# Shared-expert tiles regrouped around the routed stage (6 ahead, 19 behind) and their late bias products issued three at a time on partition quarters

## The chip, the cores and the metric

The kernel runs on one core of one Trainium2 chip. The metric is device time in microseconds (us) of one execution. The kernel before takes 478.26 us, the median of three runs (477.75, 478.26 and 478.81). The engines are named as in the profile: PE is TensorE, DVE is VectorE, ACT is ScalarE, POOL is GpSimd, SP is SyncE, which here only issues transfers.

## The reference

Input is `x` (32 batches, 100 tokens, 256 numbers; 3200 tokens in all) and a context of 361 rows of 192 numbers a batch. All is float32.

```python
x = x + xattn(layernorm(x), ctx_768, ...)          # one head, softmax over the 361 context rows
h = layernorm(x)
shared = gelu(h @ ws1 + bs1) @ ws2 + bs2           # one expert for all tokens, 256 -> 256 -> 256
aff    = softmax(h @ Wr + br)                      # 31 experts
gates  = the 3 largest of aff in each token, at their experts
routed = sum over e of gates[:, e] * (gelu(h @ We1[e] + Be1[e]) @ We2[e] + Be2[e])
out    = x + shared + routed + h
```

## The kernel before, in words

The 3200 tokens are 25 tiles of 128. The kernel has three stages, written out by hand, one instruction stream an engine, with semaphores between them.

**Attention stage.** One step a batch (`step(i)` on every engine), with the layernorms, the router and the slot numbers of the routing beside it. POOL scatters each normalised token tile three times into expert order in memory (`expert_rows_in`, L552). The rows `h`, transposed, stay in the buffer `tok`.

**Shared expert.** Each of the 25 token tiles also goes through the shared expert. On PE, `up_shared` (L1187) is four float32 products of 128x128x128, and `down_shared` is two products of 128x128x256 (L1196) and a third one for the biases (L1197). That one multiplies the transposed gates, in `gates_t`, by `b2_all`. `gates_t[:, t // 4, :]` holds the gates of four token tiles, each on 32 of the 128 partitions; `b2_all[:, t % 4, :]` holds the 32 rows of biases on the partitions of tile t and zeros on the other 96. ACT applies the gelu (L685), and DVE adds the result to `base`, the running output (L865 ahead of the routed stage, L1030 behind it). In the profile each float32 product shows as two records of PE, so that L1187 stands there with x8 a tile, L1196 with x4 and L1197 with x2.

The constant `S_E` says how many of these tiles are done ahead of the routed stage: 8. They fill PE between the end of attention and the moment at which the first routed tile can be loaded. The other 17, `late_tiles`, follow behind it.

**Routed stage.** 105 tiles (`NT`) of 128 gathered rows. SP loads each one (L443) once all scatters have landed and the table of the tiles' experts is made. PE works in the order transposes of tile t+2 (L1270), up products of t+1 (L1281), down products of t (L1292). ACT copies the transposes to `xtt` (L716) and applies the gelu. ACT also scales one tile of `base` every second routed tile (`scale_base`, L676), and in steps 22 to 29 of the attention stage the first `S_E` of them. DVE fetches weights (L978), makes the gates, and scales the result into `y_sb` (L986), which POOL scatters to `routed_rows` (L567).

**Tail.** When the last scatter has landed, SP loads `routed_rows` by the groups of `GROUPS` into places that the expert weights held (L459). DVE adds the three rows of each token, one instruction for each of the three over a whole group (L1037), and behind each group of late tiles adds the shared result of each of its tiles from a PSUM bank (L1030, `add_late`). SP then stores the group (L467). Late shared tile k uses bank `last_ps[k % 6]`; from the seventh on, PE first waits until DVE has read that bank (`shared_added`).

```python
GROUPS = [(8, 11), (0, 1), (11, 14), (1, 3), (14, 17), (3, 5), (17, 20), (5, 7), (20, 23), (7, 8), (23, 25)]
```

The work is so ordered at the start of the routed stage on PE (L1300 to L1305):

```python
            transposes(At(0, 0, W))
            transposes(At(0, 1, W))
            up_product(At(0, 0, W))
            early(S_E - 1)
```

Of the kernel before, what the change touches and what calls it, by code (L numbers as in the profile page):

```python
# [21 lines left out]
P = 128  # L22
B, LQ, LK = 32, 100, 361
D1, D2, E = 256, 192, 256
NE, TOP = 31, 3
# [6 lines left out]
KT = [P, P, LK - 2 * P]  # L32
TOKENS = B * LQ
TILES = TOKENS // P
S_E = 8
CAP = TOKENS + P
ROUTED_TILES = (TOKENS * TOP - NE) // P + NE
LIST_END = TOKENS + NE * CAP
# [15 lines left out]
XS = 6  # L54
# [53 lines left out]
FIRST = [(P * t) // LQ for t in range(TILES)]  # L108
LAST = [min(B - 1, (P * t + P - 1) // LQ) for t in range(TILES)]
EARLY1, EARLY2 = 24, 18  # L110
GROUPS = [(8, 11), (0, 1), (11, 14), (1, 3), (14, 17), (3, 5), (17, 20), (5, 7), (20, 23), (7, 8), (23, 25)]


def starts(i):
# [19 lines left out]
def program(nc, x, ctx_t, cols, rows, wqt, wkt, wvt, wo, bo, w1, be1, w2, b2, wr, br, out):  # L134
# [8 lines left out]
    with stack:  # L143
# [12 lines left out]
        NT = ROUTED_TILES  # L156
        W = XS
        w1_all = sb("w1_all", [P, NE + 1, 2 * INTER])
        w2_all = sb("w2_all", [P, NE + 1, 2 * D1])

        tok = sb("tok", [P, 2, TOKENS])
        b1_all = sb("b1_all", [P, NE + 1, 2])
        b2_all = sb("b2_all", [P, 4, D1])
        ident = sb("ident", [P, P])
        ones, tri = sb("ones", [P, P], BF16), sb("tri", [P, P], BF16)
        gates_all = sb("gates_all", [P, 28, NE + 1])
        gates_t = sb("gates_t", [P, 7, P])
# [49 lines left out]
        first = w1b_all.rearrange("p s n -> p (s n)")  # L217
# [17 lines left out]


        xt = ring(XS, "xt", [P, ROW])
        places = [tok[:, k // 4, D1 * (k % 4):D1 * (k % 4 + 1)] for k in range(8)]
        y_sb, xtt = places[0:XS], places[XS:8]
        h_sb = xt[0:SLOTS]  # L240
        up = two("up", [P, 2 * P])
        w1b = [w1b_all[:, k, :] for k in range(2)]
# [22 lines left out]
        last_ps = [bank[k][:, 0:D1] for k in (4, 5, 6, 7, 1, 0)]  # L265
# [37 lines left out]
        shared_added, sum_made, final_out = sems("shared_added", "sum_made", "final_out")  # L303
# [3 lines left out]
        LATE = 21  # L307
# [7 lines left out]

        late_tiles = [t for lo, hi in GROUPS if lo >= S_E for t in range(lo, hi)]

# [259 lines left out]
        def _(act):  # L577
# [114 lines left out]
            for i in STEPS:  # L692
# [4 lines left out]
                if SHIFT_STEP + 2 <= i < SHIFT_STEP + 2 + S_E:  # L697
                    t = i - SHIFT_STEP - 2
# [3 lines left out]
                if i == B + 1:  # L702
                    gelu_shared(0)
                    gelu_shared(1)
            for u in range(2, S_E):
                gelu_shared(u)
                if u == 7:
                    act.wait_ge(gates_transposed, 7)
                    act.activation(gates_t[:, 4:7, :].rearrange("p g q -> p (g q)"), bank[7][:, 0:3 * P],
                                   ACT.Copy).then_inc(gates_t_copied, 1)  # L710
# [20 lines left out]
            t = At(0, NT - 1, W)  # L731
# [312 lines left out]
        def _(pe):  # L1044
# [27 lines left out]
            for a in range(2):  # L1072
                for c in range(2):
                    mm = pe.matmul(bank[7][:, a * 256:a * 256 + D2 + 1], wqt_s[:, c, a * P:a * P + P], wk_aug[:, c, :],
                                   start=(c == 0), stop=(c == 1))
# [3 lines left out]
            for c in range(2):  # L1079
                mm = pe.matmul(bank[4][0:D2C, 9:10], wk_aug[:, c, P:D2 + 1], uq[:, c:c + 1], start=(c == 0), stop=(c == 1))  # L1080
# [4 lines left out]
            for c in range(2):  # L1085
                mm = pe.matmul(bank[5][0:D2C, D1:2 * D1], wv_aug[:, c, P:D2 + 1], wo_s[:, c, :], start=(c == 0), stop=(c == 1))
# [104 lines left out]
            def down_shared(u, t, to):  # L1191
                s = u % 2
                pe.wait_ge(act_made, u + 1)
                pe.wait_ge(gates_t_copied, 1 if t < 16 else 2)
                for m in range(2):
                    pe.matmul(to, up[s][:, m * P:m * P + P], w2_all[:, NE, m * D1:(m + 1) * D1], start=(m == 0), stop=False)  # L1196
                pe.matmul(to, gates_t[:, t // 4, :], b2_all[:, t % 4, :], start=False, stop=True)\  # L1197
                  .then_inc(down_made, 1)
# [13 lines left out]
            for i in STEPS:  # L1212
# [5 lines left out]
                if i == 0:  # L1218
                    for a in range(2):
                        for c in range(2):  # L1220
                            mm = pe.matmul(bank[7][:, a * 256:a * 256 + RQ], wo_s[:, c, a * P:a * P + P], wv_aug[:, c, :],
                                           start=(c == 0), stop=(c == 1))
# [41 lines left out]
            def transposes(t):  # L1264
                s, sx = t.slot(2), t.slot(XS)
                pe.wait_ge(tile_in[sx], t.turn(XS, 1) * 16)
                if t.has(2):
                    pe.wait_ge(tile_t_copied, t.count(-1))
                for c in range(2):
                    mm = pe.transpose(tile_ps[s][:, c * P:c * P + P], xt[sx][:, c * P:c * P + P], ident[:, :])  # L1270
                mm.then_inc(tile_transposed, 1)
# [13 lines left out]
            def down_product(t):  # L1285
                s = t.slot(2)
                e = bass.ds(table_entry(pe, t, 0, NE - 1), 1)
                pe.wait_ge(act_made, t.count(S_E + 1))
                pe.wait_ge(y_made, t.count(S_E - 1))
                for m in range(2):  # L1290
                    w = w2_all[:, e, m * D1:(m + 1) * D1].rearrange("p o n -> p (o n)")
                    mm = pe.matmul(down_ps[s], up[s][:, m * P:m * P + P], w, start=(m == 0), stop=(m == 1))  # L1292
                mm.then_inc(down_made, 1)
# [4 lines left out]
                down_product(t)  # L1298

            transposes(At(0, 0, W))  # L1300
            transposes(At(0, 1, W))
            up_product(At(0, 0, W))
            early(S_E - 1)
# [3 lines left out]
            down_product(At(0, NT - 2, W))  # L1307
            up_shared(S_E + NT, late_tiles[0])
            down_product(At(0, NT - 1, W))
            for k, t in enumerate(late_tiles):  # L1310
                u = S_E + NT + k
                if k + 1 < len(late_tiles):
                    up_shared(u + 1, late_tiles[k + 1])
                if k in (4, 5):
                    pe.wait_ge(y_made, S_E + NT - 5 + k)
                if k >= 6:
                    pe.wait_ge(shared_added, k - 5)
                down_shared(u, t, last_ps[k % 6])


# [46 lines left out]
```

## Time and profile before

| | |
|---|---|
| median of three runs | 478.26 us |
| the profiled execution's own time | 478.4 us |
| its span, first to last instruction | 476.7 us |
| PE busy | 453.9 us, 95% |
| DVE busy | 374.1 us, 78% |
| ACT busy | 261.6 us, 55% |
| POOL busy | 240.2 us, 50% |
| mean granted clock of PE | 0.991 of full rate |
| attention stage, with the slots and the table | 0 to about 220 us |
| routed stage on PE | about 222 to 433 us |
| tail | 433 to 476.7 us |

Busy time is an average over the three stages. What a change in one of them is worth is read from the chain of waits there. The chain of waits lists, for the work that ended last, what released it, step by step; its durations are parts of the path. In the timeline a record's duration is from its start to its end, and records of PE overlap, so that two starts tell PE's pace better than a duration.

### The profile page before, as it was taken

The page shows a single profiled execution, that of the slowest core. Times are in us where ns is not written, and L with a number is a line of the kernel's source. Part 1 is how long each engine was busy: PE and PEld are TensorE (multiplying, and loading weights), DVE is VectorE, ACT ScalarE, POOL GpSimd, SP SyncE. Part 2 cuts the span into 40 slices and gives each one's busy share as a digit, 9 for nine tenths or more (in the row PEclk, how much of TensorE's full clock was granted, in tenths as well). Part 3 has the DMA queues.
Part 4 walks back from the last instruction along what each step waited for, and adds up shares of the span by engine and source line. Part 5 has one row for each costly group of instructions (what it writes and reads, how often), then busy time and mean ns, then how long its engine had stood idle before and what let it go on. Part 6 is the DMA issues. An engine that isn't in the chain of part 4 may idle for free.

```text
span 476.7 us, 13393 instructions
## 1 busy us (share of the span) xinstructions
PE 453.9 (95%) x3168; PEld 400.5 (84%) x3168; DVE 374.1 (78%) x1622; ACT 261.6 (55%) x873; POOL 240.2 (50%) x322
## 2 busy tenths in 40 slices
PE   8899999999999999889999999999999999999993
PEld 8687877777777777678999999999999999999993
DVE  4979999999999997784777777777767777772897
ACT  1556757676767766563666665555555555553220
POOL 4222667758585857671456556444444444443000
PEclk9999999999999999989999999999999999999997
DMA  8574666768554614673566666544444444433996
GB/s 240 133 230 155 200 219 208 231 211 253 156 185 139 187 37 167 222 282 94 151 193 199 193 192 200 158 141 139 137 141 136 141 137 138 137 115 116 406 399 226
DMA packets 53452, 87.51 MB, mean 184 GB/s; under 512 B 7969, under 2 KB 31650, under 8 KB 53378
## 3 DMA queue, kind: packets, MB, share of 16 engines
q1 hardware_dynamic: 43170, 60.69, 42.6%
q0 software_dynamic: 9168, 25.49, 14.1%
q10 hardware_dynamic: 1040, 0.48, 0.6%
q8 instruction: 29, 0.48, 0.4%
q14 instruction: 45, 0.37, 0.3%
HBM read 55.02 MB, written 31.61 MB: 182 GB/s over the span
## 4 chain that ended last, share of the span: by engine, by line
PE 60%; DVE 23%; POOL 4%; issue 4%; DMA 3%; ACT 1%; SPq 0%; DVEq 0%; POOLq 0%; ACTq 0%
PE bank L1281 20%; PE bank L1292 19%; DVE base L1037 5%; PE bank L1270 5%; DVE w_all L794 3%; POOL expert_rows_in L552 2%; DVE w1b_all L746 2%; PE bank L1117 2%; PE bank L1116 2%; PE bank L1168 2%; PE bank L1128 2%; PE bank L1169 1%; DVE base L1030 1%; DMA w_all<-routed_rows 1%; DVE negmax L768 1%
## 5 line engine op out<-in xcount | busy, mean ns | idle before, releaser
L567 POOL DMA_INDIRECT routed_rows<-tok,token x105 | 101.5, 967 | 107.6 <-DVE tok L986 95.6
L685 ACT ACTIVATE up<-bank,b_all 128x128 f32<-128x128 f32 x260 | 81.1, 363 | 97.7 <-PE bank L1281 64.2
L1281 PE MATMUL bank<-tok,w1b_all 128*128 128x128 f32 x840 | 111.0, 275 | 0.0
L1292 PE MATMUL bank<-w_all,up 128*128 x420 | 108.1, 380 | 0.0
L1281 PEld LDWEIGHTS bank<-tok,w1b_all 128*128 128x128 f32 x840 | 102.1, 192 | 0.1
L986 DVE TENSOR_SCALAR tok<-bank,gate,inverse 128x256 f32<-128x256 f32 x105 | 57.0, 543 | 51.1 <-PE bank L1292 50.8
L552 POOL DMA_INDIRECT expert_rows_in<-xt,slot x75 | 74.2, 989 | 21.2 <-issue 20.6
L1292 PEld LDWEIGHTS bank<-w_all,up 128*128 128x128 f32 x420 | 71.8, 191 | 5.4
L716 ACT ACTIVATE tok<-bank 128x256 f32<-128x256 f32 x105 | 40.2, 383 | 32.4 <-PE bank L1270 31.8
L978 DVE COPY w1b_all<-w_all 128x512 f32 x105 | 44.9, 428 | 3.8 <-issue 1.7
L1270 PE MATMUL bank<-ident,xt 128*128 128x128 f32 x210 | 40.1, 273 | 0.5 <-DMA xt<-expert_rows_in 0.5
L1270 PEld LDWEIGHTS bank<-ident,xt 128*128 128x128 f32 x210 | 29.5, 141 | 11.1 <-DMA xt<-expert_rows_in 0.7
L526 POOL TENSOR_TENSOR w1b_all<-w1b_all,mhalf 128x5 f32<-128x5 f32 (+1 forms) x32 | 36.4, 1139 | 2.5
L524 POOL TENSOR_TENSOR w1b_all<-w1b_all,eps_cols 128x5 f32<-128x5 f32 (+1 forms) x32 | 8.0, 250 | 56.8 <-DVE w1b_all L849 56.5
L1128 PEld LDWEIGHTS bank<-w_all 128*128 128x128 f32 (+1 forms) x192 | 26.3, 191 | 8.8 <-ACT w_all L611 1.8
L1037 DVE TENSOR_TENSOR base<-base,w_all 128x768 f32<-128x768 f32 (+2 forms) x33 | 24.7, 762 | 9.8 <-DMA w_all<-routed_rows 9.0
L794 DVE TENSOR_SCALAR w_all<-w_all,w1b_all 128x192 f32<-128x192 f32 x96 | 31.2, 380 | 0.7 <-POOL w1b_all L526 0.6
L746 DVE BATCH_NORM_STATS2 w1b_all<-w_all 128x6 f32<-128x192 f32 x96 | 27.8, 345 | 0.0
L1196 PE MATMUL bank<-w_all,up 128*128 128x256 f32 x100 | 26.5, 389 | 1.1 <-ACT up L685 0.7
L1187 PEld LDWEIGHTS bank<-tok,w_all 128*128 128x128 f32 x200 | 26.4, 196 | 1.1
L1187 PE MATMUL bank<-tok,w_all 128*128 128x128 f32 x200 | 27.1, 281 | 0.0
L1128 PE MATMUL bank<-w_all 128*128 128x100 f32 (+1 forms) x192 | 26.0, 271 | 0.8 <-ACT w_all L611 0.8
(206 smaller groups left out, 904.6 us busy)
## 6 DMA issues: line engine op xcount, KB each, us to landing
xt<-expert_rows_in SPq DMA_DIRECT2D x105, 133.0 KB
w_all<-in_w SPq DMA_DIRECT2D x44, 256.0 KB, 4.6
w_all<-in_ctx SPq DMA_DIRECT2D x32, 288.0 KB, 3.3
w_all<-routed_rows SPq DMA_DIRECT2D x5, 1152.0 KB, 13.3
base<-in_x SPq DMA_DIRECT2D x25, 128.0 KB, 3.4
w_all<-routed_rows SPq DMA_DIRECT2D x4, 768.0 KB, 14.5
expert_rows_in<-pad_rows SPq DMA_DIRECT2D x21, 133.0 KB, 2.6
w_all<-in_w SPq DMA_DIRECT2D x2, 1280.0 KB
```

What stands on the lines that cost most here:

```text
L552: pool.indirect_dma_start(xs, bass.IndirectOffsetOnAxis(ap=slot[s4][:, k:k + 1], axis=0), h_sb[s4][:, :], None).then_inc(scattered[s4], 16)
L567: pool.indirect_dma_start(routed_rows, bass.IndirectOffsetOnAxis(ap=token[sx][:, 0:1], axis=0), y_sb[sx], None).then_inc(put[sx], 16)
L685: ins = act.activation(up[s][:, m * P:m * P + P], up_ps[s][:, m * P:m * P + P], ACT.Gelu, bias=b1_all[:, e, m:m + 1].rearrange("p o n -> p ...
L794: ins = dve.tensor_scalar(z[s4][:, k, 0:D2], c_sb[s4][:, k, :], st(i - 1)[:, k, 0:1], st(i - 1)[:, k, 3:4], ALU.subtract, ALU.mult)
L978: dve.tensor_copy(w1b[n.slot(2)][:, :], w1_all[:, bass.ds(e, 1), :].rearrange("p o n -> p (o n)"))\
L986: dve.tensor_scalar(y_sb[sx], down_ps[s], gate[s][:, 0:1], inverse[s][:, 0:1], ALU.mult, ALU.mult).then_inc(y_made, 1)
L1037: dve.tensor_tensor(base[:, lo:hi, :], base[:, lo:hi, :], rows_at(lo, hi)[:, :, k, :], ALU.add).then_inc(sum_made, 1)
L1128: mm = pe.matmul(mix_ps, z[s4][0:KT[k], k, 0:P], probs_t[s][0:KT[k], k, :], start=(k == 0), stop=(k == 2))
L1187: mm = pe.matmul(up_ps[s][:, m * P:m * P + P], w1_all[:, NE, c * INTER + m * P:c * INTER + m * P + P], tok[:, c, cut(t)], start=(c == 0), ...
L1270: mm = pe.transpose(tile_ps[s][:, c * P:c * P + P], xt[sx][:, c * P:c * P + P], ident[:, :])
L1281: mm = pe.matmul(up_ps[s][:, m * P:m * P + P], w[:, c * INTER + m * P:c * INTER + m * P + P], xtt[s][:, c * P:c * P + P], start=(c == 0), ...
L1292: mm = pe.matmul(down_ps[s], up[s][:, m * P:m * P + P], w, start=(m == 0), stop=(m == 1))
```

## The change

Five things are altered.

1. `S_E` goes from 8 to 6. Tiles 6 and 7 leave the part of PE's, ACT's and DVE's order ahead of the routed stage and are the first two late tiles. The last three blocks of `gates_t` are copied behind the gelu of tile 5. Two of the eight `scale_base` calls in the attention stage move into the routed stage.
2. `GROUPS` has twelve groups, five of three tiles, three of two and four of one. Before there were eleven: five of three, four of two and two of one.
3. The late bias product takes only the 32 partitions of its tile's quarter, comes ahead of the two down products and starts the accumulation. Those of three late tiles (`BATCH`) are issued in a row, on three quarters and three banks. The waits for the banks of all three stand ahead of the first.
4. PE waits for the DVE steps that make the table (`late_steps`) ahead of the transposes of routed tile 1.
5. `y_sb` takes the places of token tiles 0 to 5 in `tok`, and `xtt` lies in `gates_all`.

```diff
-S_E = 8
+S_E = 6
-GROUPS = [(8, 11), (0, 1), (11, 14), (1, 3), (14, 17), (3, 5), (17, 20), (5, 7), (20, 23), (7, 8), (23, 25)]
+GROUPS = [(6, 9), (0, 1), (9, 12), (1, 2), (12, 15), (2, 3), (15, 18), (3, 4), (18, 20), (4, 6), (20, 23), (23, 25)]
+BATCH = 3
...
-        places = [tok[:, k // 4, D1 * (k % 4):D1 * (k % 4 + 1)] for k in range(8)]
-        y_sb, xtt = places[0:XS], places[XS:8]
+        y_sb = [tok[:, k // 3, D1 * (k % 3):D1 * (k % 3 + 1)] for k in range(XS)]
+        xtt = [gates_all.rearrange("p k e -> p (k e)")[:, 128 + D1 * k:128 + D1 * (k + 1)] for k in range(2)]
...
-                if u == 7:
+                if u == S_E - 1:
                     act.wait_ge(gates_transposed, 7)
...
             transposes(At(0, 0, W))
+            pe.wait_ge(late_steps, LATE)
             transposes(At(0, 1, W))
...
+            def late_biases(first):
+
+                lot = late_tiles[first:first + BATCH]
+                for k, t in enumerate(lot, first):
+                    if k in (4, 5):
+                        pe.wait_ge(y_made, S_E + NT - 5 + k)
+                    if k >= 6:
+                        pe.wait_ge(shared_added, k - 5)
+                for k, t in enumerate(lot, first):
+                    q = 32 * (t % 4)
+                    pe.matmul(last_ps[k % 6], gates_t[q:q + NE + 1, t // 4, :], b2_all[q:q + NE + 1, t % 4, :], start=True, stop=False)
+
             for k, t in enumerate(late_tiles):
                 u = S_E + NT + k
+                s = u % 2
                 if k + 1 < len(late_tiles):
                     up_shared(u + 1, late_tiles[k + 1])
-                if k in (4, 5):
-                    pe.wait_ge(y_made, S_E + NT - 5 + k)
-                if k >= 6:
-                    pe.wait_ge(shared_added, k - 5)
-                down_shared(u, t, last_ps[k % 6])
+                if k % BATCH == 0:
+                    late_biases(k)
+                pe.wait_ge(act_made, u + 1)
+                for m in range(2):
+                    mm = pe.matmul(last_ps[k % 6], up[s][:, m * P:m * P + P], w2_all[:, NE, m * D1:(m + 1) * D1], start=False, stop=(m == 1))
+                mm.then_inc(down_made, 1)
```

The line numbers of the kernel after are one or two higher. On PE, between the transposes of the last gates (`bank<-ident,gates_all`) and the first routed tiles (`bank<-ident,xt`), stood before:

```order
L1197 MATMUL bank<-b_all,gates_t 128x256
L1209 MATMUL bank<-ident,gates_all 128x128 x3
L1187 MATMUL bank<-tok,w_all 128x128 x4
L1196 MATMUL bank<-w_all,up 128x256 x2
L1197 MATMUL bank<-b_all,gates_t 128x256
L1187 MATMUL bank<-tok,w_all 128x128 x4
L1196 MATMUL bank<-w_all,up 128x256 x2
L1197 MATMUL bank<-b_all,gates_t 128x256
L1270 MATMUL bank<-ident,xt 128x128 x4
```

And stands now, on PE at the same place:

```order
L1198 MATMUL bank<-b_all,gates_t 128x256
L1210 MATMUL bank<-ident,gates_all 128x128 x3
L1271 MATMUL bank<-ident,xt 128x128 x4
L1282 MATMUL bank<-gates_all,w1b_all 128x128 x4
L1197 MATMUL bank<-w_all,up 128x256 x2
```

Two shared tiles, of seven products each, have left this place, and nothing stands between the gates' transposes and the first routed tile.

On PE behind the routed stage, three late tiles in a row, before:

```order
L1187 MATMUL bank<-tok,w_all 128x128 x4
L1196 MATMUL bank<-w_all,up 128x256 x2
L1197 MATMUL bank<-b_all,gates_t 128x256
L1187 MATMUL bank<-tok,w_all 128x128 x4
L1196 MATMUL bank<-w_all,up 128x256 x2
L1197 MATMUL bank<-b_all,gates_t 128x256
```

And now (L1322 is the bias product, L1333 the two down products):

```order
L1188 MATMUL bank<-tok,w_all 128x128 x4
L1322 MATMUL bank<-b_all,gates_t 128x256 x3
L1333 MATMUL bank<-w_all,up 128x256 x2
L1188 MATMUL bank<-tok,w_all 128x128 x4
L1333 MATMUL bank<-w_all,up 128x256 x2
L1188 MATMUL bank<-tok,w_all 128x128 x4
L1333 MATMUL bank<-w_all,up 128x256 x2
```

The bias products of three tiles now stand in front of the first tile's down products.

On DVE, the adds of the tail from the group (11, 14) on, before (128x768 is an add of routed rows over three tiles, 128x512 over two, 128x256 from `w_all` over one; from `bank` it is the add of a shared result):

```order
L1037 TENSOR_TENSOR base<-base,w_all 128x768 x3
L1030 TENSOR_TENSOR base<-base,bank 128x256 x3
L1037 TENSOR_TENSOR base<-base,w_all 128x512 x3
L1037 TENSOR_TENSOR base<-base,w_all 128x768 x3
L1030 TENSOR_TENSOR base<-base,bank 128x256 x3
```

And now, on DVE from the group (15, 18) to the group (4, 6):

```order
L1038 TENSOR_TENSOR base<-base,w_all 128x768 x3
L1031 TENSOR_TENSOR base<-base,bank 128x256 x3
L1038 TENSOR_TENSOR base<-base,w_all 128x256 x3
L1038 TENSOR_TENSOR base<-base,w_all 128x512 x3
L1031 TENSOR_TENSOR base<-base,bank 128x256 x2
L1038 TENSOR_TENSOR base<-base,w_all 128x512 x3
```

The groups of tiles without a late shared result are smaller and more, and a late group of two, (18, 20), is new.

## Rows read from the trace of the kernel before

**Rows 1.** From the page: busy time of the engines, the chain by engine.

```profile
PE 453.9 (95%) x3168; PEld 400.5 (84%) x3168; DVE 374.1 (78%) x1622; ACT 261.6 (55%) x873; POOL 240.2 (50%) x322
PE 60%; DVE 23%; POOL 4%; issue 4%; DMA 3%; ACT 1%; SPq 0%; DVEq 0%; POOLq 0%; ACTq 0%
```

**Rows 2.** Chain of waits into the routed stage: start, us on the path, what.

```profile
214.52 0.96 POOL expert_rows_in L552
...
215.79 3.08 DMA expert_rows_in<-xt,slot
...
219.90 0.37 SPq L443
...
221.04 2.12 DMA xt<-expert_rows_in
...
223.20 0.44 PE bank L1270 x2
```

**Rows 3.** Timeline of PE there: start, us, line; in brackets idle before, releaser.

```profile
217.66 0.49 PE L1209 MATMUL bank<-ident,gates_all 128*128 128x128 f32 x3
217.99 1.06 PE L1187 MATMUL bank<-tok,w_all 128*128 128x128 f32 x8
...
222.36 0.38 PE L1270 MATMUL bank<-ident,xt 128*128 128x128 f32 x2
223.20 0.44 PE L1270 MATMUL bank<-ident,xt 128*128 128x128 f32 x2 [0.46 <-DMA xt<-expert_rows_in]
```

**Rows 4.** Stretches: us, busy of each engine, then PE's granted clock, DMA share, GB/s.

```profile
209.00:210.00 1.00, 1.00 (x6) 1.00 (x6) 0.93 (x7) 0.98 (x2) 0.69 (x2) 0.50 0.35 132
...
212.00:213.00 1.00, 1.00 (x5) 0.83 (x5) 0.90 (x6) 0.00 (x0) 0.95 (x1) 0.80 1.04 402
...
471.00:472.00 1.00, 0.00 (x0) 0.00 (x0) 0.96 (x3) 0.00 (x0) 0.00 (x0) 0.91 1.02 348
```

**Rows 5.** Timeline of PE, from the last small products of attention on.

```profile
208.84 1.91 PE L1187 MATMUL bank<-tok,w_all 128*128 128x128 f32 x8
211.17 1.71 PE L1196 MATMUL bank<-w_all,up 128*128 128x256 f32 x4 [0.43 <-issue]
```

**Rows 6.** Chain of waits from the end of the routed stage to the end.

```profile
433.09 0.55 DVE tok L986
...
437.05 5.50 DMA w_all<-routed_rows
...
442.64 0.97 DVE base L1037
...
473.33 0.42 DVE base L1030
```

**Rows 7.** Groups of instructions from 437 to 477 us: busy us, mean ns, idle before.

```profile
L1037 DVE TENSOR_TENSOR base<-base,w_all 128x512 f32<-128x512 f32 x12 | 8.3, 689 | 0.3
L1030 DVE TENSOR_TENSOR base<-base,bank 128x256 f32<-128x256 f32 x17 | 6.2, 415 | 0.2
L1037 DVE TENSOR_TENSOR base<-base,w_all 128x256 f32<-128x256 f32 x6 | 2.5, 422 | 0.1
```

**Rows 8.** Timeline of PE in the tail, its first and its last late tile.

```profile
432.89 1.05 PE L1187 MATMUL bank<-tok,w_all 128*128 128x128 f32 x8
433.78 1.03 PE L1196 MATMUL bank<-w_all,up 128*128 128x256 f32 x4
434.64 0.59 PE L1197 MATMUL bank<-b_all,gates_t 128*128 128x256 f32 x2
435.07 1.05 PE L1187 MATMUL bank<-tok,w_all 128*128 128x128 f32 x8
...
468.76 0.59 PE L1197 MATMUL bank<-b_all,gates_t 128*128 128x256 f32 x2
```

**Rows 9.** DMA issue of the fifth load of the tail, at about 439.3 us: count, KB, us to landing.

```profile
w_all<-routed_rows SPq DMA_DIRECT2D x1, 1152.0 KB, 13.3
```

**Rows 10.** Line L676 from 170 to 181 us: ns min/median/max, first and last start.

```profile
L676 ACT ACTIVATE base<-base,shift x2: 586/590/593, 174.0 to 179.7; 128x256 f32<-128x256 f32 x2
```

## The prediction

> **What bounds the kernel now.** I read the page first: PE is busy 95% of the span and has 60% of the chain, DVE 23% [rows 1]. That is a mean over three stages. The edits touch only the joints between them, so the chain of waits at both joints decides.
>
> At the first joint, the start of the routed stage, the chain doesn't run over PE. It runs over POOL's scatters, the last issued at 215.79 us and landed 3.08 us later, over SP's loads of the routed tiles, the first issued at 219.90, and over the load of tile 1, issued at 221.04 and landed 2.12 later, at 223.16. PE then starts the transposes of tile 1 at 223.20 [rows 2]. The timeline of PE shows what the two shared tiles there are: at 217.99 the products of tile 6 begin, and PE reaches the transposes of routed tile 0 at 222.36 [rows 3]. With the same 2.12 us the load of tile 0 lands at 219.90 + 2.12 = 222.02. The two tiles fill, almost to the tenth, a wait for a transfer. PE even waits another 0.46 us for tile 1 [rows 3].
>
> From 223.2 to 433 us PE has no wait and is the bound. At the second joint the chain leaves PE for good: the last scaling on DVE at 433.09, scatters, the load of the first group from 437.05 to 442.55, and then DVE adds without a pause, from 442.64 to the last one at 473.33 [rows 6]. Over the adds of one and two tiles and the shared results DVE was idle 0.6 us in all [rows 7]. PE has finished its last late tile at 468.76 + 0.59 = 469.35 [rows 8], and DVE picks that tile up only some 4.4 us later, with the second half of the row at 473.33 [rows 6]. So the tail's end is DVE's, and PE has slack in it.
>
> **The change part by part.**
>
> *Two shared tiles fewer ahead of the routed stage.* They take 222.36 − 217.99 = 4.4 us of PE [rows 3], but the load of tile 0 lands at 222.02 and that of tile 1 at 223.16 as before: scatters, table and SP's order are not altered. Routed tile 0 can start 0.3 us earlier, and the up products behind tile 1's transposes no earlier. Gain on the path: 0. PE instead has nothing to do from 217.66 + 0.49 = 218.15 to 222.02, that is 3.9 us.
>
> *What the idle stretch does to PE's clock.* Twice in this trace the granted clock fell from 2.4 to 1.2 GHz (1.00 to 0.50): at 209, after 2 us in which PE had only a few small products, and in the slice 471 to 472, after PE had stopped at 469.35, some 2.5 us before [rows 4, 8]. An idle stretch of 3.9 us is longer than that one, so I expect a fall here. Its price, by the first case: eight products of L1187 took 1.91 us and four of L1196 1.71 us, against 1.06 and 1.03 at full rate [rows 5, 8 and 3], together 1.5 us more. By another way: steady work began again at 208.84, the slice 212 to 213 reads 0.80, so full rate was back at 212.4, 3.6 us later. Here work begins with the transposes at 222.0 and the path starts at 223.2, so the path has 222.0 + 3.6 − 223.2 = 2.4 us at half rate and loses 1.2; if only the work from 223.2 on counts, it loses 3.6 / 2 = 1.8. I take 1.5. The bounds are 0 (no fall) and 3.0 (two such stretches). What is behind it on PE is the routed stage without any slack, so all of it arrives at the end.
>
> *The added wait for the table's steps* (`late_steps`): its last step on DVE is the copy behind the gates' transposes of 217.66 [rows 3], done by 219; PE stands ahead of tile 1, whose data lands at 223.16. It costs 0, and would cost only what passes 223.2. The moved buffers cost 0: same shapes, same engines, and no transfer more.
>
> *ACT.* Two calls of `scale_base` leave the attention stage (the ones at 174.0 and 179.7, 0.59 us each [rows 10]) and go to the routed stage, where ACT is off the chain (1% of it [rows 1]). If each stood on the path they would give 1.2 us. I take 0: from 178 us on PE runs the chain there, with ACT in it only for copies and exponentials. Bound: −1.2 to 0.
>
> *DVE in the tail.* Two more adds of shared results: 6.2 us / 17 = 0.36 us each [rows 7], +0.7. Of the adds of routed rows, one group of two tiles becomes two groups of one: −3 x 0.689 + 6 x 0.422 = +0.5 [rows 7]. The elements are the same, and the excess is the fixed part of three more instructions. Sum +1.2 at these durations; neighbours overlap by some hundredths (three shared adds stand in 1.0 to 1.08 us), so I take +1.1, between 0.9 and 1.3. Nothing covers it, since DVE had no pause.
>
> *Loads of the tail.* The first two groups have three tiles and one as before, so DVE starts as before, relative to the end of the routed stage. The fifth load landed at 439.3 + 13.3 = 452.6 with 12 tiles in all [rows 9]; now 11 tiles are in by the fifth. DVE wants it at 442.64 + 2 x 4.0 (three adds of 1.0 and three of 0.36) + 2 x 1.26 = 453.2. At most one more issue on SP stands before the stores. I take 0; bound +0.6.
>
> *Bias products in threes.* On PE, up products take 433.78 − 432.89 = 0.89 us a tile, down 0.86, bias 0.43 [rows 8]: 2.18 a tile. No product on a quarter of the partitions is in this trace, so three of them cost between 0.43 (side by side) and 1.29 us (one after the other). Around each lot PE may have to run empty twice; a pair of records lasts 0.59 against a pace of 0.43 [rows 8], so I count 2 x 0.16. PE then needs 5.25 + 0.32 + 0.43 = 6.0 us for three tiles, or 6.9. From 433.78 six lots and one tile end at 433.78 + 36.0 + 1.5 = 471.3; the third lot waits for DVE's first group (446.6, PE is there at 445.8), so 472.1. DVE asks for the last tile at 473.7 + 1.1 = 474.8. What the batching saves is therefore off the path: 0. With 6.9 a lot, PE ends at 476.7, and DVE waits 1.9. Between the ends I take side by side, since PE already overlaps the records of neighbours; and a PE that is faster by nothing still misses by less than 2 us.
>
> The page of the Trainium skill "TensorEngine Tiling (Array Packing)", section "Tiling Modes", Key Properties, states that tiles of the array run weight loads and products in parallel, and also that a change of tiling mode drains TensorE, which speaks against seven short excursions into it. No row here shows either. By the first rule a lot saves 0.86 us, by the second it gives back what the drains cost; the sum is the same under both as long as a lot stays under 6.6 us.
>
> **Sum.** 478.4 (own time of the profiled execution) + 1.5 (clock) + 1.1 (DVE) + 0 + 0 = 481.0. The profiled execution is 0.1 above the median of 478.26, so **480.9 us**.
>
> **The rivals.**
>
> *The clock stays at full rate.* The idle stretch ends before anything falls. For it: the clock's mean over the whole execution is 0.991, so that short waits of PE elsewhere have not lowered it. Against: the tail, where 2.5 us were enough [rows 4]. Time: 478.3 + 1.1 = 479.4.
>
> *The bias products run one after the other, with drains.* Place: the last lots of the tail, where DVE waits for the last two banks. Time: 480.9 + 1.9 = 482.8. It decides from 6.6 us a lot on.
>
> *Not slower: the routed stage starts earlier.* One mechanism: the data of the first routed tiles is there before 222 us, because the steps ahead of it (ACT's two scalings, and what PE does between 205 and 218 us) get quicker and with them POOL's nine scatters. It decides if the last scatter is issued before 215.8. If PE were free to start at 218.15, the gain would be 4.2 us and no clock would be lost: 478.3 + 1.1 − 4.2 = 475.2. By ACT alone, −1.2 at most: 478.3 + 1.5 + 1.1 − 1.2 = 479.7. For it: PE's 95%. Against: POOL issued scatters back to back, and the chain goes over them [rows 2].
>
> *The change doesn't shorten PE's work in the tail because banks are waited for in threes.* Lots 3 to 6 stand on adds that DVE made 0 to 5 us earlier by the same count; only the third waits, 0.8 us, off the path. Priced above.
>
> **How the numbers follow.** Forecast 0.60 (own range 480.2 to 482.4), full clock 0.13, serial bias products 0.12, ACT's part with −1.2 0.07, early start 0.08. A measurement here can tell 0.2%, about 1 us, from no change; that is below 477.3, or above 479.2. Full clock at 479.4 is half on either side of that. ACT's case at 479.7 is two thirds above it. Slower: 0.60 + 0.07 + 0.12 + 0.04, about 0.82, which I lower to 0.80, since both prices rest on one stretch each; same 0.06 + 0.03 and that difference, 0.12; faster 0.08. The range for 8 in 10 runs from the full-clock case, with the lower bound of DVE's term (0.9) and 0.3 of spread, to the serial case: 478.9 to 482.9.
>
> **What would show it.** Right, if PE has a gap of 3 to 4 us ahead of the first routed transposes, the clock reads 0.50 in the slices behind it, up products of routed tile 0 start at about 223.5 and last nearly 2 us, the routed stage is as long as before otherwise, and DVE's adds last 32.5 us without a pause. The bias step is right if the three of a lot start close together and DVE never waits for PE. Wrong, if the first routed products start before 222 us, if the clock reads 1.00 throughout, or if DVE waits for L1333 at the end.

## The result, and the profile after

The kernel after takes 483.03 us (median of four runs, 481.91 to 485.89), against 478.53 us of the kernel before beside it (four runs, 477.75 to 478.87). The ratio is 1.0077, with a 95% interval of 1.0043 to 1.0112: slower by 3.7 us, where the two medians differ by 4.5. On another chip, with six runs of it and 23 of the kernel before (experiment 4), the ratio was 1.0065 (1.0043 to 1.0087). The profiled execution is the shortest of the four, 481.91 us with a span of 480.2, 3.5 us over the span before. The ratios carry the argument; absolute times differ by 1 to 2 us between chips.

The page, its busy times and its chain, against [rows 1]:

```profile
PE 454.6 (95%) x3168; PEld 398.4 (83%) x3168; DVE 374.5 (78%) x1625; ACT 262.3 (55%) x873; POOL 240.2 (50%) x322
PE 59%; DVE 26%; issue 4%; POOL 3%; DMA 2%; ACT 1%; SPq 0%; DVEq 0%; POOLq 0%; ACTq 0%
```

PE is as busy as before, 454.6 us against 453.9. The chain has moved from PE and POOL towards DVE: the tail is longer.

PE's timeline at the start of the routed stage (start, duration, line; idle before in brackets), which answers to [rows 3]:

```profile
219.47 0.49 PE L1210 MATMUL bank<-ident,gates_all 128*128 128x128 f32 x3
222.18 0.41 PE L1271 MATMUL bank<-ident,xt 128*128 128x128 f32 x2 [2.22 <-DMA xt<-expert_rows_in]
223.41 0.66 PE L1271 MATMUL bank<-ident,xt 128*128 128x128 f32 x2 [0.82 <-DMA xt<-expert_rows_in]
223.86 1.92 PE L1282 MATMUL bank<-gates_all,w1b_all 128*128 128x128 f32 x8
225.57 1.50 PE L1197 MATMUL bank<-w_all,up 128*128 128x256 f32 x4
...
227.56 1.06 PE L1282 MATMUL bank<-gates_all,w1b_all 128*128 128x128 f32 x8
```

The first routed tile starts no earlier than before (222.18 against 222.36, tile 1 at 223.41 against 223.20), and its up products take 1.92 us. The second tile's up products start at 227.56; before they started at 225.89:

```profile
225.89 1.06 PE L1281 MATMUL bank<-tok,w1b_all 128*128 128x128 f32 x8
```

The stretches of the same profile have the granted clock in the third column from the right, as in [rows 4]:

```profile
222.00:223.00 1.00, 0.41 (x2) 0.20 (x2) 0.90 (x3) 0.33 (x1) 0.00 (x0) 1.00 0.54 136
223.00:224.00 1.00, 0.59 (x3) 0.62 (x4) 0.00 (x1) 0.06 (x1) 0.00 (x0) 0.56 0.52 135
224.00:225.00 1.00, 1.00 (x7) 1.00 (x6) 0.00 (x0) 0.39 (x1) 0.00 (x0) 0.50 0.48 136
226.00:227.00 1.00, 1.00 (x5) 0.86 (x4) 0.00 (x0) 0.55 (x2) 0.00 (x0) 0.74 0.24 84
```

The clock fell to 1.2 GHz just as the data of the second routed tile came (landed at 223.27, see below).

The chain of waits into the routed stage, against [rows 2]:

```profile
216.88 0.45 PE bank L1198 x2
217.35 0.42 DVE base L866
...
219.02 0.47 SPq L332
...
221.13 2.14 DMA xt<-expert_rows_in
```

It no longer runs over POOL's scatters. It runs over PE's early shared tiles, which a low clock from 209 to 216 us had slowed, over the add of an early tile on DVE, the table and SP's reading of it. The time hardly changes by that, since the first load was issued at 219.99, against 219.90 before. The chains of experiments 3 and 4, the other profiles with 6 ahead and no filling products, run over the same instructions.

The chain of waits around the tail, against [rows 6]:

```profile
434.74 0.56 DVE tok L987
...
438.70 5.35 DMA w_all<-routed_rows
...
444.14 0.97 DVE base L1038
...
476.08 0.42 DVE base L1031
```

The 3.5 us of the two spans divide as follows. The last routed scaling is 1.65 us later (434.74 against 433.09), and the tail's first add 1.50 (444.14 against 442.64). DVE's adds last from 444.14 to 476.83 = 32.69 us against 442.64 to 474.08 = 31.44: +1.25. The ends are those of the last two adds, after and before:

```profile
476.08 0.75 DVE L1031 TENSOR_TENSOR base<-base,bank 128x256 f32<-128x256 f32 x2
```

```profile
473.33 0.75 DVE L1030 TENSOR_TENSOR base<-base,bank 128x256 f32<-128x256 f32 x2
```

The rest, 3.5 − 1.5 − 1.25 = 0.75 us, lies behind the last add, in the last store. DMA of the last 3.6 us of the kernel after:

```profile
q1 hardware_dynamic: 272, 0.26, 21.5%
q14 instruction: 1, 0.01, 1.0%
...
out<-base SPq DMA_DIRECT2D x1, 256.0 KB, 2.9
```

And of the same stretch of the kernel before, from 473.1 us on:

```profile
q1 hardware_dynamic: 272, 0.26, 21.4%
...
out<-base SPq DMA_DIRECT2D x1, 256.0 KB, 2.1
```

The same 272 packets took 0.8 us longer to land, and one packet of queue q14, an instruction fetch, ran among them. The kernel before has that packet too, but behind its last instruction. From its end at 476.7 on:

```profile
q14 instruction: 1, 0.01, 0.8%
```

### The profile page after: what moved, and what is told of

Read it like the earlier page. It is cut to its first block, busy times and chain, and to the rows that moved or that the text cites. A ratio compares the mean times of both kernels' runs of the same rounds, so it can differ in the third digit from the quotient of the medians.

```text
span 480.2 us, 13383 instructions
## 1 busy us (share of the span) xinstructions
PE 454.6 (95%) x3168; PEld 398.4 (83%) x3168; DVE 374.5 (78%) x1625; ACT 262.3 (55%) x873; POOL 240.2 (50%) x322
## 4 chain that ended last, share of the span: by engine, by line
PE 59%; DVE 26%; issue 4%; POOL 3%; DMA 2%; ACT 1%; SPq 0%; DVEq 0%; POOLq 0%; ACTq 0%
PE bank L1282 20%; PE bank L1293 19%; DVE base L1038 5%; PE bank L1271 5%; DVE w_all L795 3%; DVE w1b_all L747 2%; PE bank L1118 2%; PE bank L1117 2%; PE bank L1169 1%; PE bank L1197 1%; DVE base L1031 1%; PE bank L1129 1%; POOL expert_rows_in L553 1%; DVE negmax L769 1%; PE bank L1170 1%
## 5 line engine op out<-in xcount | busy, mean ns | idle before, releaser
L1282 PE MATMUL bank<-gates_all,w1b_all 128*128 128x128 f32 x840 | 111.8, 276 | 0.0
L1282 PEld LDWEIGHTS bank<-gates_all,w1b_all 128*128 128x128 f32 x840 | 103.0, 193 | 0.1
L717 ACT ACTIVATE gates_all<-bank 128x256 f32<-128x256 f32 x105 | 40.2, 383 | 34.2 <-PE bank L1271 34.2
L795 DVE TENSOR_SCALAR w_all<-w_all,w1b_all 128x192 f32<-128x192 f32 x96 | 31.4, 383 | 0.5 <-POOL w1b_all L527 0.5
L1061 PE MATMUL bank<-ident,w_all 128*128 128x128 f32 (+1 forms) x96 | 22.6, 272 | 3.6 <-DVE w_all L795 3.5
```

The lines of the kernel that those rows point to most:

```text
L795: ins = dve.tensor_scalar(z[s4][:, k, 0:D2], c_sb[s4][:, k, :], st(i - 1)[:, k, 0:1], st(i - 1)[:, k, 3:4], ALU.subtract, ALU.mult)
L1282: mm = pe.matmul(up_ps[s][:, m * P:m * P + P], w[:, c * INTER + m * P:c * INTER + m * P + P], xtt[s][:, c * P:c * P + P], start=(c == 0), ...
```

## Experiments

Each is compared with the kernel before on the same chip. "6 ahead" is the kernel after, "8 ahead" the kernel before, each with the edit named. "Filling products" multiply the identity into a bank that nobody reads.

### 1. Six ahead, PE kept busy in the gap

```diff
+            for k in range(14):
+                pe.matmul(bank[6][:, 0:P], ident[:, :], ident[:, :], start=True, stop=True)
             pe.wait_ge(table_made, 1)
```

> The kernel after, with 14 products of the identity into a bank that nobody reads (0.22 us each, 3.1 us in all) in PE's gap ahead of the first routed transposes. My theory (the gap costs PE's clock, and the routed stage begins at 1.2 GHz): the clock reads 1.00 in the slices behind 222 us, eight products of the first routed tile take 1.06 instead of 1.92 us, and of the 4.5 us lost only the longer DVE tail (1.1 to 1.3) and up to 0.8 at the last store are left: 479.6 to 480.4, with runs as close together as those of the kernel before. Rival (the time is lost elsewhere: last store, moved buffers, waits in threes): 482 to 483 as the kernel after.

Measured: ratio 1.0026 (1.0007 to 1.0045), median 480.76. The kernel after beside it (experiment 4) had 1.0065, so that 0.39%, or 1.9 us, is gone. PE's timeline and a stretch of this kernel:

```profile
219.35 3.29 PE L1262 MATMUL bank<-ident 128*128 128x128 f32 x28
222.48 0.75 PE L1273 MATMUL bank<-ident,xt 128*128 128x128 f32 x4
223.38 1.16 PE L1284 MATMUL bank<-gates_all,w1b_all 128*128 128x128 f32 x8 [0.15 <-ACT gates_all L717]
```

```profile
223.00:224.00 1.00, 0.85 (x7) 0.62 (x6) 0.00 (x0) 0.71 (x2) 0.00 (x0) 1.00 0.43 118
```

Eight products take 1.16 us and not 1.92, the clock reads 1.00, and the second tile's up products start at 225.89, where they did before. The rival, that the time is lost elsewhere, falls for this part. That the two starts agree to the hundredth is in part chance, because the chain of this profile runs over the filling products and not over a load:

```profile
219.52 3.13 PE bank L1262 x28
```

They end at 222.65, and PE goes on without a wait for data. With them PE has only 4.4 − 3.1 = 1.3 us less to do there than in the kernel before. What was expected of the spread didn't come: the runs lie between 479.87 and 483.09, no closer than those of the kernel before on this chip. The cause of that stays open. Experiment 11 names one for 8 ahead, but experiment 12, the same remedy with 6 ahead, isn't faster than experiment 10.

### 2. Eight ahead, with the batching alone

The last loop of PE is that of the kernel after; `S_E` and `GROUPS` are those before.

> The kernel before with the bias products in threes alone (8 shared tiles ahead, the old groups). My theory (PE has over 4 us of slack in the tail, so what it saves or loses there is hidden): 478.5, no change within 0.2%, while PE's last late product ends 2 to 2.5 us earlier than 469.35. Rival (the batching itself costs, by drains or by waits for three banks): 479 to 480.

Measured: 1.0002 (0.9983 to 1.0020), no change. Its span was 478.0, with the routed stage's end on DVE at 434.57, 1.48 later than before, so that the times of the two profiles have to be shifted by that. PE's end of the tail:

```profile
466.40 0.70 PE L1321 MATMUL bank<-b_all,gates_t 32*128 32x256 f32 x4
467.03 1.99 PE L1332 MATMUL bank<-w_all,up 128*128 128x256 f32 x8
```

PE ends at 469.02 − 1.48 = 467.5, 1.8 us earlier than before (469.35), less than the 2 to 2.5 expected, and nothing of it arrives.

### 3. Six ahead, without the batching

> The kernel after without the batching: bias products one by one, over all 128 partitions, behind the down products. PE then needs 2.19 us a late tile and ends its 19 tiles at about 475.4 us on the clock of the profile after, while DVE asks for the last at 476.4. My theory: as the kernel after, within 0.3 us. Rival (with 19 late tiles PE becomes the bound of the tail and the batching is what prevents it): 1 us or more slower than the kernel after, and DVE waits for PE in the last groups.

Measured: 1.0081 (1.0057 to 1.0105) against 1.0065 (1.0043 to 1.0087) with the batching: the intervals overlap widely, and the difference of 0.8 us is not told from none. The timelines of PE and DVE:

```profile
475.03 0.59 PE L1198 MATMUL bank<-b_all,gates_t 128*128 128x256 f32 x2
```

```profile
474.10 2.14 DVE L1038 TENSOR_TENSOR base<-base,w_all 128x512 f32<-128x512 f32 x3
476.27 0.75 DVE L1031 TENSOR_TENSOR base<-base,bank 128x256 f32<-128x256 f32 x2
```

PE is done at 475.62 and DVE begins the last two shared adds at 476.27. DVE never waits for PE. That 19 late tiles need the batching is not so, though by 0.6 to 1 us only.

### 4. The kernel after again

> The kernel after once more, on the same chip as the others: 482 to 484 if the result stands, with a spread of 2 to 4 us between runs. If that spread comes from where the clock's changes fall, the runs with the lower mean clock are the longer ones.

Measured: 1.0065 (1.0043 to 1.0087), median 482.47, 481.76 to 483.20. The result stands. The spread was 1.4 us and not 2 to 4, and five of the six runs had a mean clock of 0.984 or 0.985, the sixth 0.989 without being the fastest, so that within these six the mean clock doesn't order the times. In its profile the first up products again took 1.92 us.

### 5 and 6. What stands ahead of the last store

Experiment 5 exchanges (20, 23) and (4, 6) in experiment 1's `GROUPS`; experiment 6 puts (7, 8) ahead of (20, 23) in those before.

> The kernel of the first experiment (6 tiles ahead, PE kept warm) with the groups (20, 23) and (4, 6) exchanged, so that a store of two tiles and not one of three stands ahead of the last. In all kernels with 6 tiles ahead the last store took 2.5 to 3.2 us to land, with 8 ahead 2.1, though it is the same 256 KB. Theory (the store ahead of it, larger and nearer, delays the last): 2.1 us to landing and 0.5 to 0.8 us less than the first experiment, about 480.2 where that had 480.8. Rival (it has another cause, such as the number of stores): 2.5 us or more, no change.

> The converse: the kernel before with (7, 8) moved ahead of (20, 23), so that the store of three tiles stands directly ahead of the last, as in the kernel after. Theory of the store ahead: the last one takes 2.5 us or more, and the time grows by 0.5 to 0.8 us, 0.15%. Rival: 2.1 us, no change.

Measured: 1.0021 (1.0005 to 1.0037) for experiment 5, and its last store took 3.2 us with the store of two tiles ahead of it; 1.0014 (0.9995 to 1.0033) for experiment 6, and its last took 2.1 with the three tiles ahead. The theory of the store ahead falls with both. Over the ten profiles up to experiment 8 the difference was the instruction fetch: in the last 3.6 us of all five kernels with twelve groups there was a packet of q14, and the last store took 2.9 to 3.2 us; in all five with eleven groups there was none, and it took 2.1 or 2.2.

Experiment 6's profile showed something more. It belongs to a run of 480.09 us, and its PE was late:

```profile
210.94 2.05 PE L1196 MATMUL bank<-w_all,up 128*128 128x256 f32 x4 [1.20 <-issue]
...
213.63 1.92 PE L1187 MATMUL bank<-tok,w_all 128*128 128x128 f32 x8
...
224.24 0.60 PE L1270 MATMUL bank<-ident,xt 128*128 128x128 f32 x4
```

After the fall at 209 the clock stayed low until 216, not 212.4 as in [rows 4]. PE reached the first routed tile at 224.24, when both tiles' data had come, and not at 222.36. So the order with 8 ahead is not just in time in every execution. In this one the shared tiles made the routed stage late, and the chain there runs over PE from 208.5 to 223.8 us with no transfer in it.

### 7 and 8. POOL makes the adds of the groups without a late result

```diff
+            for n_mine, g in enumerate(ours):
+                lo, hi = GROUPS[g]
+                pool.wait_ge(rows_in[g], 16)
+                for k in range(TOP):
...
+                    pool.tensor_tensor(base[:, lo:hi, :], base[:, lo:hi, :], rows_at(lo, hi)[:, :, k, :], ALU.add).then_inc(pool_summed, 1)
```

> The kernel before with POOL, idle in the tail, making the adds of the groups without a late shared result (4 groups, 8 tiles, 12 instructions, some 8 us on DVE). Theory (the tail's end is DVE's): DVE is 8 us freer, and the end comes nearer to what binds next, PE's last late tile at 469.35 or the last load at 465.1 with its group's 2.8 us of adds: 3 to 4.5 us faster, 474 to 475.5, and DVE now waits for PE or for loads. Rival (POOL's adds over 128x512 take several us each, or slow DVE's own, as both work on SBUF): no gain, or slower.

> The same with the bias products in threes. Theory: once DVE no longer ends the tail, PE's late tiles do, and what the batching takes from them (0.45 us a lot, some 2.5 us) shows at last: 0.5 to 2 us less than the same kernel without. Rival (the transfers, 13 MB at 400 GB/s, end it): no difference between the two.

Measured: 0.9993 (0.9974 to 1.0012) and, with the batching, 1.0010 (0.9992 to 1.0027). No gain that can be measured, and the rival has it. Groups of instructions in the tail of experiment 7 (busy us, mean ns, idle before):

```profile
L1048 DVE TENSOR_TENSOR base<-base,w_all 128x768 f32<-128x768 f32 x15 | 20.1, 1343 | 10.4 <-DMA w_all<-routed_rows 10.1
L584 POOL TENSOR_TENSOR base<-base,w_all 128x512 f32<-128x512 f32 x9 | 16.3, 1818 | 2.7 <-DMA w_all<-routed_rows 2.2
...
L1040 DVE TENSOR_TENSOR base<-base,bank 128x256 f32<-128x256 f32 x17 | 6.2, 417 | 0.2
```

DVE's adds of three tiles went from 956 ns to 1343 on average, some to 1.92 us, twice the time, while those that read a PSUM bank stayed at 417. POOL's took 1.8 us over two tiles against 0.69 on DVE. The groups without a late result are five with fifteen adds, and not the four with twelve of the expectation. So DVE was freed of 9 x 0.689 + 6 x 0.422 = 8.7 us, and 15 x 0.39 = 5.8 of them were given back. Another 1.24 us went into a wait for the load of the third late group, which DVE now reached before its data. DVE's adds last 30.1 us instead of 31.4; a gain of that size, 0.28%, lies at the edge of the interval.

### 9 and 10. What brings the fetch into the last store

> The kernel before with eight empty instructions on SP ahead of its store loop, nothing else. In all five profiles of kernels with 6 tiles ahead an instruction fetch (queue q14, 10 KB) runs during the last store, which then lands in 2.9 to 3.2 us; in all five with 8 ahead there is none in it, and it lands in 2.1 to 2.2. Theory (the fetch belongs to SP's stream and comes when SP has reached a certain count of instructions, and the last store's packets on one DMA engine queue behind it): the fetch moves into the last store, which takes 2.9 us, and the time grows by 0.7 us. Rival (another engine's stream, or bound to the six tiles otherwise): 2.1 us, no change.

> The kernel of the first experiment (6 ahead, PE kept warm) with 11 groups: (1, 2) and (2, 3) are one. SP has one load and one store less, DVE three adds less. Theory: DVE's tail is 0.2 us shorter, and if the fetch belongs to SP's stream it is out of the last store again (2.1 us): 0.9 us less than the first experiment in the profile's span. Rival: 0.2 us less, the last store 2.9 us.

Measured: 0.9993 (0.9972 to 1.0015) for experiment 9, with 2.1 us for the last store: eight instructions more on SP don't move the fetch. It comes 1.1 us behind the last instruction, as in the kernel before (1.2). Experiment 10: 0.9994 (0.9979 to 1.0009), with 2.1 us for the last store and a span of 476.6 against 478.7; 0.8 us of these 2.1 were already there at the first add (441.79 against 442.62), an earlier arrival of the transfers, 0.4 in DVE's adds and the rest in the store. So with eleven groups the fetch is away from the last store with 6 ahead too: it goes with the number of groups, not with the tiles. Here it comes 1.7 us behind the last instruction. Experiments 7 and 8 have no such packet in the tail or behind it; there SP has as many transfers as in the kernel before, and DVE fifteen adds fewer. With experiment 9 that speaks against SP's stream and for DVE's, but none of the runs was made to test it. At which count the fetch comes stays open. So does whether the fetch itself holds up the packets; it was present in five of five profiles with the slow store and in none of the nine others, which is more than a coincidence and less than a proof.

### 11 and 12. The fall at 209 us

Four filling products each in PE's waits at 206.6 and 210 us; experiment 12 has also those of experiment 1 and eleven groups.

```diff
+                    if t == TILES - 1:
+                        filler(4)
                     pe.wait_ge(mask_made, t + 1)
...
             up_shared(3, 3)
+            filler(4)
             early(2)
```

> The kernel before with eight products of the identity in PE's two gaps at 206.6 and 210 us (four in each), where the clock falls at about 209. Of the runs of the kernel before, those of mean clock 0.990 took 480 to 481 us and those of 0.995 and more 477.4 to 479.6. Theory (a fall that lasts long there makes PE's last early tiles late for the first routed tile): no fall, all runs near 478, 0.3% below the kernel before on the same chip. Rival (the chain there is POOL's and the clock is beside it): no change.

> 6 tiles ahead, 11 groups, and filling products in both places. Theory: it is free of the clock's cost, and against the kernel before with the early filling alone only DVE's tail is longer, by 1.0 us (two adds of shared results and one group): 0.2% above that one. Rival (6 tiles ahead cost something else still, or nothing once PE is warm): 0.4% above it or more, or equal.

Measured: experiment 11 has 0.9975 (0.9959 to 0.9990), median 478.29 against 479.88, and its twelve runs lie between 477.16 and 478.96, those of the kernel before beside it between 477.56 and 482.70. Of these 35 runs before, the 17 with a mean clock of 0.991 or less have a median of 480.07, the 9 in between 479.79, the 9 with 0.995 or more 478.30. All twelve runs of experiment 11 have 0.995 or more. PE's timeline and a stretch of experiment 11, against [rows 4, 5]:

```profile
206.14 1.06 PE L1094 MATMUL bank<-ident 128*128 128x128 f32 x8
...
208.53 1.13 PE L1193 MATMUL bank<-tok,w_all 128*128 128x128 f32 x8
...
221.49 0.38 PE L1277 MATMUL bank<-ident,xt 128*128 128x128 f32 x2
222.34 0.44 PE L1277 MATMUL bank<-ident,xt 128*128 128x128 f32 x2 [0.47 <-DMA xt<-expert_rows_in]
```

```profile
209.00:210.00 1.00, 1.00 (x11) 1.00 (x11) 0.93 (x6) 1.00 (x1) 0.86 (x1) 1.00 0.37 136
```

The clock stays, and the routed stage is bound by its data. This version beats both kernels: 0.25% under the one before, and by the ratios 0.9% under the one after.

Experiment 12: 1.0014 (0.9999 to 1.0030), that is 0.39% or 1.9 us above experiment 11, where 1.0 was expected. That is as near to the rival (0.4% or more) as to the theory (0.2%), and with these intervals neither is excluded. In its profile the last routed scaling is at 432.57 and DVE's adds last 32.25 us against 31.50; but the first group's load took longer than in any other:

```profile
436.54 6.75 DMA w_all<-routed_rows
```

Elsewhere it was 5.2 to 5.5 us. Whether that is one execution or comes with this kernel was not tried further; the difference of the two profiles is 0.75 by the adds and 1.3 by that load, and their routed stages start and end within 0.2 us of each other. Against experiment 10, the same kernel without the early filling, the early filling gained nothing: 1.0014 against 0.9994, with intervals that overlap. What it gave with 8 ahead wasn't seen with 6 ahead.

## Why the prediction was right or wrong, point by point

**The sign and the two causes: right.** Six ahead starts the routed stage no earlier, because transfers set its start; PE's gap costs the clock; DVE's tail gets longer. Each could be seen in the trace before, at the joint where the chain left PE. In the profile after, the table, late by the early fall, and not the scatters, released the loads, but 0.1 us later only.

**The clock, +1.5: right in size, by a shorter gap.** The second routed tile was 227.56 − 225.89 = 1.67 us later. Of this 0.1 is later data (landed at 223.27, not 223.16) and 0.1 a later start of PE. It began 0.14 us behind the landing, as in all six profiles with 6 ahead whose chain runs over this load, and 0.04 behind it in all six with 8 ahead. The added wait for `late_steps` stands there, and it would explain the 0.1, though no run takes it out by itself; the prediction had it at 0. So some 1.46 is the clock's. Experiment 1 puts the clock at 1.9 by the ratios, with an uncertainty of more than 1 us. The gap was 2.2 us of PE and not 3.9: in this execution the early fall lasted until 216 and had already eaten 1.8 us of it (the gates' transposes at 219.47, not 217.66). A second fall came all the same. That a gap of little more than half the predicted length cost what was predicted is in part luck.

**DVE's tail, +1.1: measured 1.25**, within its range of 0.9 to 1.3. The counts and durations carried it.

**PE in the tail, 0: right.** A lot of three bias products takes 0.64 us from start to start (435.52 to 436.16 below), between the bounds of 0.43 and 1.29, and some 0.1 on either side beyond the pace of its neighbours. Three tiles take 6.1 us; 6.0 was said. The third lot waits for DVE 0.55 us; 0.8 was said.

```profile
434.54 1.05 PE L1188 MATMUL bank<-tok,w_all 128*128 128x128 f32 x8
435.52 0.71 PE L1322 MATMUL bank<-b_all,gates_t 32*128 32x256 f32 x6
436.16 1.13 PE L1333 MATMUL bank<-w_all,up 128*128 128x256 f32 x4
...
448.35 0.71 PE L1322 MATMUL bank<-b_all,gates_t 32*128 32x256 f32 x6 [0.55 <-DVE base L1031]
```

So three products on different quarters take half of the 1.29 us of three one after the other, and not a third; and what goes with the change to quarters and back is about 0.2 us a lot. Experiments 2 and 3 show that neither matters to the time. The Trainium skill's page "TensorEngine Tiling (Array Packing)", section "Tiling Modes", states both that such products run in parallel and that a change of mode drains TensorE; the 0.64 us agree with the first, and the 0.1 us on either side don't contradict the second.

**The transfers of the tail, 0: this step failed.** The prediction counted the loads and the order of the groups, and let the last store stand as it was. The loads did cost nothing: behind the first one DVE waits for none. The last store took 0.75 to 0.8 us more, past the bound of +0.6. What brings it is the twelfth group: with twelve an instruction fetch falls into the last 3 us, where every transfer is on the path, and with eleven it comes behind the end. That the fetch is what delays the store is not shown.

**"The load of tile 0 lands as PE arrives": true of the profiled execution, and not of every one.** I took one execution's 0.3 us of margin for the kernel's. Experiment 6's profile shows PE 1.9 us late there after a long fall at 209. How many runs of the kernel before are such isn't known: their mean clocks alone don't tell, since the profiled one had 0.991 and wasn't late, and experiment 6's had 0.990. Of the six profiles with 8 ahead and no early filling, experiment 6's is the only one whose chain runs over PE there. In the other five the second routed tile waited for its data, and that varies too. The last scatter took from 2.5 to 4.2 us to land, here in experiments 2 and 11:

```profile
215.49 4.24 DMA expert_rows_in<-xt,slot
```

```profile
215.50 2.51 DMA expert_rows_in<-xt,slot
```

So late shared tiles are one source of the spread, and late scatters are another. Six ahead has 4.4 us less to do there, 1.3 with the filling products of experiment 1: a gain that the sum lacked. It may be why experiment 1 stands only 0.26% above the kernel before, though the adds and the store, 1.25 + 0.75 us, would make 0.42%, and why experiment 10, with the slow store gone, is level with it; no run separates it from the rest. The rival "the routed stage starts earlier" looked for a gain at this place, but from quicker scatters, and not from a PE that is late in some executions.

**ACT's two calls, 0: right within some tenths.** Where the chain shows it, the last scatter was issued at 215.3 to 215.6 us with 6 ahead and at 215.5 to 216.1 with 8 ahead, so that some tenths of their 1.2 us can have arrived at most.

**The size.** 2.6 us were forecast and 3.7 came (3.1 on the second chip). The median of 483.03 lies above the forecast's own range of 480.2 to 482.4 and just over the wide one; by the ratio, on the 478.26 of the prediction, it is 481.9, inside both. The missing part is the store in the profile, and, in the first four runs, one of 485.89 with a mean clock of 0.977, the lowest of all.

## What to carry to other kernels

Work that fills an engine's wait for a transfer is free where it stands; moved to a stage that another engine bounds it costs that engine, and here it also lets PE's clock fall just as the PE-bound stage begins. Ahead of such a stage a few useless products can be worth more than the order of the useful ones: eight of them, 1.8 us of PE, took 0.25% off this kernel and much of its spread (1.8 us between its 12 runs, 5.1 between the 35 of the kernel before). And before a joint is called just in time, look at more executions than the profiled one: a spread of a few tenths of a per cent that goes with the mean clock is a hint that some may be late.

## What the runs showed of the hardware

- After the same work of PE up to 209 us the granted clock fell at 209 and was back at 212.4 in the kernel before, at 216 in experiment 6, and in experiment 9 it didn't fall there at all. The gap ahead of the routed stage cost 1.5 us in the profiled execution.
- The last scatter of the same nine took from 2.45 us (experiment 10) to 4.24 us (experiment 2) to land.
- POOL and DVE adding in SBUF at the same time slow DVE: adds of 768 columns went from 0.96 to as much as 1.92 us, while DVE's adds with an operand in PSUM kept their 0.42. POOL, with DVE adding beside it, needed 1.17 us for 256 columns and 1.82 for 512.
- Products on three different 32-partition quarters and three banks took 0.64 us together, against 0.43 for one over all partitions at the usual pace.
- An instruction fetch, one packet, stood in the last store in all five profiles in which that store took 2.9 to 3.2 us to land, and in none of the nine in which it took 2.1 or 2.2. There it came behind the last instruction or not at all.
